# Moving side work inside the recurrent slots of a graph stack, clearing padded matrices on GpSimd alone, and reordering and splitting the work on weights

### Which function is being tuned?

```python
x = layernorm(x + prelu(adj @ (x @ W0) + bias0))
x = layernorm(x + adj @ (x @ W1) + bias1)
h = x
for l in range(5):                      # gated recurrent layers
    agg = A^T @ (h @ weight[l])
    gi, gh = agg @ w_ih.T + b_ih, h @ w_hh.T + b_hh
    r, z = sigmoid(i_r + h_r), sigmoid(i_z + h_z)
    n = tanh(i_n + r * h_n)
    h = (1 - z) * n + z * h
x = layernorm(x + h * nodemask[..., None])
# five node groups of 25, 9, 7, 6 and 6 of the first 25 nodes
for g in groups:
    An = D^-1/2 (adj[g, g] + I) D^-1/2
    t = relu(An @ (x[g] @ W1[g]) + b1[g])
    fused[g] += softmax(fusion_w)[g] * relu(An @ (t @ W2[g]) + b2[g])
x = layernorm(x + fused)
```

### What does the change do?

- Slots: on GpSimd `piece_a`, `degrees` and `zeros` stand behind z*h instead of ahead of it, and `scales` is done in piece 4 instead of piece 3. On ScalarE the four parts of `apply_x2` go to pieces 0, 1, 3, 4. On VectorE the second statistics are split over pieces 1 and 2, the moments go to piece 3.
- Padded matrices: ScalarE's copies of zeros are gone; GpSimd clears all sixteen parts, one in each slot of `ZERO_AT`.
- Head: the blocks of the small groups are cut out by ScalarE in phase A (group 0 is read where it was loaded), the normalisation is split in 20 places instead of 9, the powers in 7 instead of 14; the stores and loads of the blocks stand earlier, those of `n2` in two halves each.
- Weights: the loads are in another order; the second bias is split by GpSimd, not VectorE; absolute values come from ScalarE (`sizes`), with one reduction on VectorE; the scaling is spread over steps 2 to 7 and stands between `sloped` and `bent` of a step; a sigmoid of `alpha` is run in step 3.

```diff
@@ SyncE: loads
             load_a(0)
+            load_bias(0, bias0, w_ld_bias)
             sp.dma_start(alpha[:, :], prelu_a.partition_broadcast(P)).then_inc(w_ld_bias, 16)
             sp.dma_start(w0_sb[:, :], w0).then_inc(w_ld_w0, 16)
+            load_a(1)
...
-            load_a(1)
+            load_a(2)
+            load_bias(1, bias1, w_ld_bias1)
+            sp.dma_start(w1_sb[:, :], w1).then_inc(w_ld_w1, 16)
...
                 for par in range(2):
                     r = par * SLOTS + OFFS[g]
-                    in_n2.append((n2v[r:r + SIZES[g], :, r:r + SIZES[g]], an[g][:, par:B:2, :]))
+                    for q0 in (0, PAIRS_ALL // 2):
+                        q1 = q0 + PAIRS_ALL // 2
+                        in_n2.append((n2v[r:r + SIZES[g], q0:q1, r:r + SIZES[g]],
+                                      an[g][:, 2 * q0 + par:2 * q1:2, :]))
@@ GpSimd
+            second_bias()
             def piece_a(part, k, has):
-                if part == 3 and has(5):
+                if part == 4 and has(5):
                     scales(k, has)
             def zeros(t):
                 w = B * SLOTS // ZERO_PARTS
-                if t == ZERO_M2:
-                    pool.wait_ge(a_x2, STEPS_A)
-                    nc.gpsimd.memset(m2[:, 0:w], 0.0).then_inc(m2_zero, 1)
...
+                if t in ZERO_AT:
+                    i = ZERO_AT.index(t)
+                    pad, zero = (m2, m2_zero) if i < ZERO_PARTS else (n2, n2_zero)
+                    part = i % ZERO_PARTS
+                    if i == 0:
+                        pool.wait_ge(a_x2, STEPS_A)
+                    nc.gpsimd.memset(pad[:, part * w:(part + 1) * w], 0.0).then_inc(zero, 1)
             def slot_b(at, t):
...
-                a = piece_of(t)
-                if a:
-                    piece_a(*a)
-                degrees(t)
-                zeros(t)
                 x = at(2)
                 if x:
...
                     nc.gpsimd.tensor_tensor(ZH[s % 2][:, :], ZW[s % 2][:, :], HT[s][:, :], ALU.mult).then_inc(b_zh, 1)
+                a = piece_of(t)
+                if a:
+                    piece_a(*a)
+                degrees(t)
+                zeros(t)
@@ ScalarE
+            def sizes():
+                act.wait_ge(w_ld_raw, 16 * 3)
+                nc.scalar.activation(w_size[:, :], sc_raw[:, 0:(2 * 3 + L) * P], ACT.Abs).then_inc(w_size_s, 1)
+            def group_blocks(i):
...
+                nc.scalar.activation(ca[g][:, r0:r0 + ni, c0:c0 + nj], a25[:, i0:i0 + ni, j0:j0 + nj], ACT.Copy)\
+                  .then_inc(l3_cut, 1)
-                if part in (0, 4) and has(7):
-                    apply_x2(k, (0, 1) if part == 0 else (2, 3))
-            def zeros(t):
-                w = B * SLOTS // ZERO_PARTS
-                for at, pad, zero in ((ZERO_M2, m2, m2_zero), (ZERO_N2, n2, n2_zero)):
-                    if t - at in ZERO_ACT:
-                        part = 1 + ZERO_ACT.index(t - at)
-                        act.wait_ge(zero, 1)
-                        nc.scalar.activation(pad[:, part * w:(part + 1) * w], pad[:, 0:w], ACT.Copy).then_inc(zero, 1)
+                if part in (0, 1, 3, 4) and has(7):
+                    apply_x2(k, ((0, 1, 3, 4).index(part),))
@@ VectorE
             def step_a(k, has):
                 if has(1):
                     sloped(k)
+                weights(k)
...
             def weights(k):
-                if k == 0:
+                if k == 2:
                     weights_top()
                     fusion_top()
-                if k == 1:
-                    bias_parts(1)
-                if k == 2:
+                if k == 3:
                     weights_all()
                 if k == 4:
                     weights_scaled()
+                if k == 5:
+                    weights_times()
+                if k == 6:
+                    unscales()
+                if k == 7:
                     gate_biases()
...
-                if part == 2 and has(5):
-                    second_stats(k)
+                if part in (1, 2) and has(5):
+                    some_stats(k, (0, 1) if part == 1 else (2, 3))
+                if part == 3 and has(5):
                     second_moments(k)
@@ places
-PRODUCTS, FIRST_X = 6, 14
-L3_DEG, L3_AN, L3_POWS = 6, 12, 14
-L3_AT = (6, 9, 11, 13, 90, 91, 93, 95, 97)
-POW_AT = (27, 28, 30, 39, 47, 48, 50, 59, 67, 68, 70, 79, 87, 88)
-AN_AT = 100
+PRODUCTS, FIRST_X = 7, 16
+CUT_FROM = 17
+L3_DEG, L3_AN = 6, 21
+L3_AT = (3, 4, 8, 9, 13, 14, 32, 33, 44, 45, 46, 47, 48, 49, 52, 53, 64, 65, 66, 67)
+POW_AT = (15, 16, 17, 19, 27, 28, 30)
+AN_AT = 70
 ZERO_PARTS = 8
-ZERO_M2, ZERO_N2, ZERO_ACT = 31, 51, (1, 2, 3, 4, 5, 13, 14)
-M2_LOAD, M2_PER = 106, 1
-N2_LOAD, N2_PER = 138, 1
-V_LOAD = 101
+ZERO_AT = (31, 45, 46, 50, 51, 65, 66, 70, 71, 85, 86, 90, 91, 105, 106, 110)
+M2_LOAD, M2_PER = 76, 1
+V_LOAD = 108
+N2_LOAD, N2_PER = 118, 1
```

More of the change, by code:

```diff
@@ L176, in graph_stack_kernel @@
         mask_sb = prep(P)
+        w_size = prep((2 * 3 + L) * P)
         bias_in = [prep(D) for i in range(2)]
@@ L182, in graph_stack_kernel @@
         small = prep(P, rows=SMALL)
-        w_max, w_min, w_abs = prep(2 * 3 + L), prep(2 * 3 + L), prep(2 * 3 + L)
+        w_abs = prep(2 * 3 + L)
         w_top, top_all, top_bc = prep(1), prep(1, rows=1), prep(1)
@@ L187, in graph_stack_kernel @@
         rest = prep(1)
+        gate_table = prep(1)
         prep = pieces(v1)
@@ L192, in graph_stack_kernel @@
         cmp_a = v2[:, 0:sum(SQ)]
+        a25 = adj25[:, :].rearrange("s (i j) -> s i j", i=NODES)
+        ca = [a25] + [cmp_a[:, SQ_OFFS[g]:SQ_OFFS[g] + SQ[g]].rearrange("s (i j) -> s i j", i=SIZES[g])
+                      for g in range(1, NG)]
         tile = pieces(m2)
@@ L226, in graph_stack_kernel @@
         w_ld_w0, w_ld_w1 = sem("w_ld_w0"), sem("w_ld_w1")
-        w_ld_bias = sem("w_ld_bias")
+        w_ld_bias, w_ld_bias1 = sem("w_ld_bias"), sem("w_ld_bias1")
+        w_size_s = sem("w_size_s")
+        w_bias1 = sem("w_bias1")
+        l3_cut = sem("l3_cut")
         w_ld_v = sem("w_ld_v")
@@ L424, in _, with load_bias @@
             load_a(0)
-            for i, b in enumerate((bias0, bias1)):
-                sp.dma_start(bias_in[i][0:BIAS_K, :], b.partition_broadcast(BIAS_K)).then_inc(w_ld_bias, 16)
+            def load_bias(i, b, signal):
+                sp.dma_start(bias_in[i][0:BIAS_K, :], b.partition_broadcast(BIAS_K)).then_inc(signal, 16)
+            load_bias(0, bias0, w_ld_bias)
             sp.dma_start(alpha[:, :], prelu_a.partition_broadcast(P)).then_inc(w_ld_bias, 16)
             sp.dma_start(w0_sb[:, :], w0).then_inc(w_ld_w0, 16)
+            load_a(1)
             sp.dma_start(sc_raw[:, 0:3 * P].rearrange("p (g d) -> p g d", g=3),
@@ L440, in _ @@
             sp.dma_start(small[6 + NG:SMALL, :], l3_b1.rearrange("g (c p) -> (g c) p", p=P)).then_inc(w_ld_tr, 16)
-            load_a(2)
-            sp.dma_start(w1_sb[:, :], w1).then_inc(w_ld_w1, 16)
+            load_a(3)
             sp.dma_start(fw[:, :], fusion_w.partition_broadcast(P)).then_inc(w_ld_fw, 16)
-            load_a(3)
             def load_b(s, it):
@@ L451, in _ @@
                 load_a(k)
+                if k == 8:
+                    sp.dma_start(adj25[:, :].rearrange("s (i j) -> s i j", i=NODES),
+                                 adj[:, 0:NODES, 0:NODES]).then_inc(w_ld_a25, 16)
                 if k in (10, 12):
@@ L456, in _ @@
                     load_b(k // 2 - 8, 0)
-            sp.dma_start(adj25[:, :].rearrange("s (i j) -> s i j", i=NODES),
-                         adj[:, 0:NODES, 0:NODES]).then_inc(w_ld_a25, 16)
             n2v = n2[:, :].rearrange("p (q c) -> p q c", c=2 * SLOTS)
@@ L464, in _ @@
             in_m2, in_n2 = [], []
+            PAIRS_ALL = B // 2
             for g in range(NG):
@@ L605, in _, with second_bias, four @@
             nc.gpsimd.memset(twice_b[0:NODES, :], EPS).then_inc(w_twice, 1)
+            def second_bias():
+                r0, r1, r2 = 0, BIAS_ROWS, 2 * BIAS_ROWS
+                b, rest, kn = bias_in[1], bias_rest[1], bias_kn[1]
+                def four(t, lo, hi):
+                    return t[lo:hi, 0:D].unsqueeze(1).to_broadcast([hi - lo, G4, D])
+                pool.wait_ge(w_ld_bias1, 16)
+                pool.wait_ge(w_twice, 4)
+                pool.wait_ge(w_consts, 5)
+                nc.gpsimd.tensor_copy(v4(kn[r0:r1, :]), four(b, r0, r1)).then_inc(w_bias1, 1)
+                pool.wait_ge(w_bias1, 1)
+                nc.gpsimd.tensor_copy(rest[0:BIAS_K, :], b[0:BIAS_K, :]).then_inc(w_bias1, 1)
+                pool.wait_ge(w_bias1, 2)
+                nc.gpsimd.tensor_tensor(b[0:BIAS_K, :], b[0:BIAS_K, :], rest[0:BIAS_K, :], ALU.subtract)\
+                  .then_inc(w_bias1, 1)
+                pool.wait_ge(w_bias1, 3)
+                nc.gpsimd.tensor_copy(v4(kn[r1:r2, :]), four(b, r1, r2)).then_inc(w_bias1, 1)
+                pool.wait_ge(w_bias1, 4)
```

(139 more changed lines are left out.)

### Where does the old version spend its time?

The page is one execution under the profiler, slowest core; times in us unless marked ns, Lnnn a source line. Parts: engine busy times, 40 slices in busy tenths (PEclk is TensorE's granted clock), DMA queues, the critical chain, the costliest instruction groups (busy, mean ns, idle before and its releaser), DMA issues.

```text
span 1022.8 us, 19394 instructions
## 1 busy us (share of the span) xinstructions
PE 956.1 (93%) x6010; PEld 577.0 (56%) x6010; DVE 824.9 (81%) x2094; ACT 777.0 (76%) x1323; POOL 738.9 (72%) x831
## 2 busy tenths in 40 slices
PE   5899998889999999999999989999999999989894
PEld 5899997444444444444554444455555445558783
DVE  5799998787778887897899799789879887965555
ACT  2588887677788888888888868788887877865552
POOL 2578889555688887888898778879878886974201
PEclk9999999999999999999999999999999999999997
DMA  5243442233543374456437534964653494450121
GB/s 163 84 125 109 141 129 32 51 73 52 101 78 78 57 150 78 63 94 116 83 53 145 96 52 81 171 122 61 125 117 60 92 135 75 74 100 12 31 61 30
DMA packets 295338, 90.72 MB, mean 89 GB/s; under 512 B 222447, under 2 KB 295108, under 8 KB 295236
## 3 DMA queue, kind: packets, MB, share of 16 engines
q1 hardware_dynamic: 295236, 89.49, 44.9%
HBM read 28.67 MB, written 8.81 MB: 37 GB/s over the span
## 4 chain that ended last, share of the span: by engine, by line
PE 67%; DVE 9%; ACT 8%; issue 8%; POOL 5%; DMA 2%; SPq 1%; POOLq 0%; DVEq 0%; ACTq 0%
PE psum L1472 14%; PE psum L1477 14%; PE psum L1473 14%; PE psum L1410 10%; PE psum L1504 5%; PE psum L1552 2%; PE psum L1585 2%; DVE shared L1280 2%; DMA shared<-shared 2%; ACT shared L889 2%; POOL shared L724 1%; PE psum L1571 1%; PE psum L1408 1%; ACT shared L871 1%; PE psum L1435 1%
## 5 line engine op out<-in xcount | busy, mean ns | idle before, releaser
L724 POOL TENSOR_TENSOR shared<-shared 128x512 f32<-128x512 f32 x160 | 203.3, 1270 | 26.3 <-ACT shared L918 26.2
L678 POOL TENSOR_TENSOR shared<-shared 128x512 f16<-128x512 f32 x128 | 149.4, 1167 | 72.4 <-ACT shared L871 72.2
L1472 PE MATMUL psum<-shared,wh_hi 128*128 128x512 f16 x480 | 182.3, 380 | 15.4 <-ACT shared L889 10.8
L1477 PE MATMUL psum<-shared,wx_hi 128*128 128x512 f16 x480 | 182.1, 379 | 9.7 <-DVE shared L1292 9.7
L1472 PE MATMUL psum<-shared,wx_hi 128*128 128x512 f16 x480 | 181.9, 379 | 0.0
L1473 PE MATMUL psum<-shared,wx_lo 128*128 128x512 f16 x480 | 181.9, 379 | 0.0
L1477 PE MATMUL psum<-shared,wh_hi 128*128 128x512 f16 x480 | 181.9, 379 | 0.0
L1473 PE MATMUL psum<-shared,wh_lo 128*128 128x512 f16 x480 | 181.9, 379 | 0.0
L1266 DVE SCALAR_TENSOR_TENSOR shared<-psum,bhn,shared 128x512 f32<-128x512 f32 x160 | 119.8, 749 | 69.4 <-ACT shared L889 67.0
L918 ACT ACTIVATE shared<-psum,brz,unscale 128x512 f32<-128x512 f32 x160 | 123.7, 773 | 40.0 <-PE psum L1477 39.9
L853 ACT ACTIVATE shared<-psum 128x512 f16<-128x512 f32 x160 | 95.5, 597 | 64.6 <-PE psum L1504 64.6
(11 more groups left out here) (178 smaller groups left out, 1746.5 us busy)
## 6 DMA issues: line engine op xcount, KB each, us to landing
m<-in_adj_dram SPq DMA_DIRECT2D x32, 256.0 KB, 3.0
m<-in_x_dram SPq DMA_DIRECT2D x32, 256.0 KB, 3.5
adjr<-in_adj_dram SPq DMA_DIRECT2D x32, 256.0 KB, 3.1
out_dram<-x SPq DMA_DIRECT2D x8, 768.0 KB
shared<-shared SPq DMA_TRANSPOSE x192, 3.1
out_dram<-shared SPq DMA_DIRECT2D x32, 50.0 KB
v<-in_L_gnn_W_dram SPq DMA_DIRECT2D x10, 128.0 KB, 2.8
x3q<-x SPq DMA_DIRECT2D x16, 50.0 KB
```

Of the source, the lines that this page charges most:

```text
L678: nc.gpsimd.tensor_tensor(HT_LO[s % 2], HT[s][:, :], HT_HI[s % 2], ALU.subtract).then_inc(b_htl, 1)
L724: nc.gpsimd.tensor_tensor(ZH[s % 2][:, :], ZW[s % 2][:, :], HT[s][:, :], ALU.mult).then_inc(b_zh, 1)
L1472: mm(dst, w_h[:, col:col + P], h[:, :], start=start, stop=False)
L1477: return mm(dst, w_h[:, col:col + P], lo[:, :], start=False, stop=stop)
```

### How long did it take before?

| what | value |
|---|---|
| time, median of 3 (lowest, highest) | 1023.65 us (1021.09, 1024.59) |
| profiled execution, its own time | 1024.64 us |
| span of that execution | 1022.8 us |
| mean granted TensorE clock | 0.99 |
| busy: PE (TensorE) | 956.1 us, 93% |
| busy: DVE (VectorE) | 824.9 us, 81% |
| busy: ACT (ScalarE) | 777.0 us, 76% |
| busy: POOL (GpSimd) | 738.9 us, 72% |
| PE busy in 0 to 20, 20 to 40, 40 to 60 us | 11.53, 15.81, 18.20 us |
| PE busy in 200 to 220, 400 to 420, 500 to 520, 600 to 620 us | 18.24, 19.47, 20.00, 17.34 us |
| granted clock in 20 to 60 us | 0.91 |

### What did the forecast say?

It took the kernel to be bound by TensorE, so its idle time and low clock count: 1023.65 - 11 (recurrent stretch) - 5 (start) = 1007.65 us, taken as 1009 us, range 1001 to 1019.

### What happened to the run time?

Faster: a run takes 3.1% less time than it did.

The kernel after takes 993.53 us in the median of its four runs, the kernel before 1023.88 us beside it. One run after took 2005.1 us, which nothing here explains; the ratio, 0.9694 with a 95% interval of 0.9653 to 0.9736, leaves it out and rests on the other three, of 989.12, 992.21 and 994.85 us. The profiled execution is the one of 989.12 us, the fastest, with a span of 987.3 us; the profiled execution before (1024.64 us) is as slow as the slowest run before.

A forecast was written before the change was run, and what follows sets the result against it.

The forecast's parts named there:

- The recurrent phase, forecast 11 us: Recurrent stretch: 5 us back from ScalarE's waits, 5 us from VectorE's, 1 us from block loads moved earlier.
- ScalarE's waits, forecast 5 us: Recurrent stretch: TensorE idles 10.8 us for ScalarE's reset-gate sigmoid; fourteen zero copies leave ScalarE; 5 us counted back.
- VectorE's waits, forecast 5 us: Recurrent stretch: TensorE idles 9.7 us for VectorE's low half of the messages; 5 us counted back.
- The move of GpSimd's work: Recurrent stretch: GpSimd's phase-A and power work runs behind z*h; no size of its own given.
- The block loads, forecast 1 us: Recurrent stretch: block loads moved earlier give back 1 us.
- The list of 30 us: Recurrent stretch: TensorE's idle time by the engine work that ends each wait, about 30 us over all.
- The start, forecast 5 us: Start of the kernel: some 8 us of waits can go, about 3 us are given back, net 5 us.
- What was to be given back: Start: the size pass on ScalarE and the reduction, now inside step 2, give back about 3 us.
- the 8 us that could go: Start: waits of 2.63 us (step 1 inputs), 2.76 us (second bias), 2.54 us (weight scaling); some 8 us can go.
- the low clock: Start, after the 2.54 us wait: eight products take 1.99 us instead of about 1.05 us.
- The way to a slower end: GpSimd: fourteen more memsets, at most about 1.3 us each, about 18 us, could hold up low halves of h; 1030 us.
- The discount: Whole kernel: the sum of 1007.65 us is taken as 1009 us, as one wait often uncovers the next.

### Why was the prediction wrong?

The forecast was 1009 us with a range of 1001 to 1019; the kernel takes 993.53 us. The direction was right; the sizes were not, and most of VectorE's waits had their cause on another engine than the forecast looked at.

**What made the kernel faster.** The main cause is that TensorE hardly waits any more in the recurrent phase: in the two profiled executions that stretch went from 735.7 to 709.6 us with the same products at the same clock. Its two largest parts are shown by putting them back. On GpSimd the scales of phase A (small operations that make the factors of its second normalisation) no longer stand, waiting, ahead of z*h, the product of update gate and old state that the new h needs. With them put back to piece 3 and ahead of z*h, TensorE lost 8.1 us again and the kernel took 1000.1 us. With the fourteen copies of zeros put back on ScalarE it lost 5.7 us at the same clock and the kernel took 997.6 us. Read from the two traces alone, and not tried apart: the applies of phase A (ScalarE's last operation of that normalisation), one instead of two in a slot, about 3.6 us (seven waits at the reset gate, 0.51 us of lost time each, are gone); the transposes that waited for transfers, 5.0 to 2.0 us of lost time; the normalisation of the blocks in smaller pieces, 5.3 to about 3.0 us. About 3.5 us of the 26 are not put down to a part. A further 9.1 us come from the start, before the recurrent phase; they too are read from the two traces, and no part of the start was put back.

Lost time is counted by the starts of TensorE's products: what exceeds the distance that they have without a wait.

**The recurrent phase, forecast 11 us, measured 26 us.** The step that failed is the sum of what the recurrent phase would give back, "11 us, little over a third of the 30 us". It was a share put on a list of waits, not a count of the waits whose cause the change removes. Of the idle time listed in the recurrent stretch, 26.9 us before, 3.9 us are left. The terms:

- ScalarE's waits, forecast 5 us: the zero copies gave about 6 us and the single applies about 3.6 us. The copies were not looked up in the trace; each lasts 0.89 us and stood in front of the reset gate's sigmoid, which TensorE waits for next, so each cost 0.54 us or a little more, fourteen times.
- VectorE's waits, forecast 5 us, with only VectorE's own normalisation given as a cause on the path: some 8 us of lost time, with the waits at the reset gate that follow from them, were GpSimd's. The waits of 1.35 us for the low half of the messages end a chain in which VectorE waits 1.75 us for z*h, and z*h stands behind scales that wait over 4 us for ScalarE's work of the next slot. The move of GpSimd's work was named in the forecast, but it had no price. The normalisation itself gave about 2.3 us.
- The block loads, forecast 1 us: about 3 us, if the shorter waits of the transposes are theirs. This size is rough, as the waits that are left took 1.0 to 3.0 us in the five executions that have the loads in their new places.
- The list of 30 us was read wrong in two ways. 3.3 us of it lie ahead of the recurrent phase, at the end of phase A, and are there after the change as well. And a row shows idle time only from the end of the product before, which lies 0.16 us behind the moment at which the next could have started. Counted by the starts of products, 38.3 us were lost and 12.0 us still are.

**The start, forecast 5 us, measured 9.1 us.** The waits that the forecast named did go: step 1 begins 2.3 us earlier, since its inputs are loaded earlier; with the second bias off VectorE step 4 begins 5.3 us earlier, and with the scaling spread over steps step 7 begins 9.8 us earlier. Two terms were mis-sized. What was to be given back was put too high (3 us): the pass over the sizes took 1.38 us on ScalarE and the reduction 1.61 us on VectorE, but the waits of TensorE right behind them are 1.02 and 0.53 us. And the 8 us that could go were the sum of three waits, without the low clock that was named beside them: 3.3 us in four groups of products between 22 and 47 us and 1.4 us in two groups of step 1 are gone. In none of the five executions with the new start does the granted clock fall between 14 and 160 us; that fits long waits having brought it down, which is not shown.

**The way to a slower end** was that fourteen more memsets on GpSimd would hold up the recurrence, 18 us of work at up to 1.3 us each. They take 0.80 us each and stand behind z*h, and no wait of TensorE in the recurrent phase after is put down to GpSimd.

**The discount** from 1007.65 to 1009 us, because one wait often uncovers the next, was not needed: after the change the longest wait of the recurrent phase is 1.1 us. Waits that follow from each other went together: with the scales put back, four waits for the low half came back, and behind each a wait for the reset gate.

### What carries over to other kernels?

Follow a wait back over every engine in its chain before giving it a price: the engine that ends it may itself have waited for another, and that one for work of a later slot. When side work is placed in a slot of a pipelined loop, ask what its own waits need, and never let one that is met in the next slot stand in front of work that the loop hangs on. To price waits of a matmul engine, add up the distances of the starts and not the idle time shown, and count the waits whose cause goes instead of taking a share.

### What did the runs show of the hardware?

- A product of 512 columns is shown as 0.38 us long, but the next starts 0.2165 us later; so a wait of up to about 0.16 us does not show as idle time at all, and every longer one is shown 0.16 us too short.
- A float32 memset of 128x848 on GpSimd takes 0.80 us, less than the copy of the same size on ScalarE (0.89 us).
- After waits of 2.54 and 2.76 us at the start of the kernel before, TensorE's granted clock was at the low level for part of the next 5 us (0.66 in the mean of 22 to 27 us, 0.70 in that of 41 to 46.5 us). After a wait of 2.60 us at the end of phase A it fell in two of six executions and stayed at the high level in four. Where it fell, the recurrent phase lost 1.0 and 1.7 us by it, as much as some of the effects that are looked for here; so the clock of a stretch has to be read before two executions are compared.
